# Cross-attention on eight cores: transposed scores of both pairs at the head of a step in two 64-row halves, then all maxima, then values

## The chip, the cores and the metric

One Trainium2 chip, all eight cores, each with its own 4 of the 32 batches and no traffic between cores. The metric is device microseconds of the slowest core for one launch.

## The reference

A post-norm decoder layer in float32: self-attention over 100 tokens with 32 heads of 16, cross-attention of those tokens to a context of 1444 tokens with 8 key/value heads (each shared by 4 query heads), and a gated feed-forward of 1792. The part that is changed is the cross-attention:

```python
x = _rmsnorm(hidden_states, ln_w)
q = jnp.einsum('bqd,hd->bqh', x, wq).reshape(B, Qlen, N_HEADS, HEAD_DIM)
k = jnp.einsum('bkd,hd->bkh', encoder_hidden_states, wk).reshape(B, Klen, N_KV_HEADS, HEAD_DIM)
...
scores = jnp.einsum('bhqd,bhkd->bhqk', q, k) / np.sqrt(HEAD_DIM).astype(np.float32)
attn = jax.nn.softmax(scores.astype(jnp.float32), axis=-1).astype(q.dtype)
out = jnp.einsum('bhqk,bhkd->bhqd', attn, v)
```

## The kernel before

Three stages run one after the other on each core: `encode` (self-attention, the projections of the context, the first maxima; to about 217 us), `attend` (cross-attention, 217 to 485 us) and the feed-forward. A float32 value is kept as a high and a low part, and a product is three products of parts; for scores the parts of query and key are stacked in the contracted rows: 3 x 16 = 48 rows (`STACK`) for one key/value head, called a group.

`attend` works on 8 parts (`PARTS`): 4 batches times 2 halves of the key/value heads. A part has two pairs of groups (`PAIRS`). The tiles `kst` (keys) and `qst` (queries) hold group 0 in rows 0 to 47 and group 1 in rows 48 to 95; rows 96 and 97 of `kst` are ones, and the same rows of `qst` hold the negated maximum of each query's scores, high and low part. A product over all rows is then a score less its maximum, transposed (keys in the output's rows), and ScalarE takes the exponential at once. The 1444 keys are cut into `KT` = 12 tiles of 120 or 121 keys, so there are 96 steps `s` = 12 h + k. In step s TensorE issues, in program order (`step_work`, the loop at L1790): `scores(s, 0)` (2 products of 400 columns, one for each group of pair 0, L1731), two maxima, `scores(s, 1)`, a third maximum, `values(s - 1)` (four fp32 products that write 17 rows each at partitions 0, 32, 64, 96; L1745), and a fourth maximum where there is one. ScalarE's exponentials (L1830) read one PSUM tile for each pair, so `scores(s + 1, p)` waits for the exponential of pair p of step s.

A "maximum" is one of the 38 (`MAXIMA`) pieces of work of the part after the next ones: a product of 128 query columns with 480 or 484 keys (L120) into one of three PSUM banks (`MX`, taken in turn by everything named in `place`), and a VectorE reduction (L1861) that frees the bank. Two of the 38 (L125, three products) take the 32 columns that are left over, for the three key ranges at once. `taken_by(s)` spreads them over the steps: four in the steps to s = 7 (five in s = 0 and 3), then three, and a fourth in the steps with k = 1 and k = 7, with the last in s = 78 (`LEAD` = 5). When the 38 of a part are reduced, VectorE folds them (L1866), TensorE turns the result (`turn`, L1716, in the third place of the step with k = 7), VectorE splits it into high and low part (L1886 to L1893), and SyncE sends 6 rows into `qst` (L105, L106), which the first scores of that part wait for. The last maxima of `encode` belong to part 0; its six rows are issued at the end of `encode`.

Other work between them: `out` (k = 1, turns the output of the part before), and in parts 2, 4 and 6, for the batch that has just ended, `o_turned` (k = 2), `proj` (k = 4), `norm` (k = 6, no bank) and `x2_turned` (k = 7); the others take a bank each. VectorE reads `o_turned` and `x2_turned` twice (high part L1915, low part L1917) before the bank is free. ScalarE also squares the feed-forward's weights (L1844), 42 pieces between steps 8 and 85.

Each engine runs its own instructions in the order written, so a wait holds all that stands behind it.

## Time and profile before

| | |
|---|---|
| time, median of 3 runs (lowest, highest) | 574.16 us (573.84, 575.23) |
| time of the profiled execution | 572.19 us |
| its span on the slowest core | 570.4 us |
| spans of the eight cores | 565.7 to 570.4 us |
| granted TensorE clock, mean of a core | 0.972 to 0.979 |
| TensorE, VectorE, ScalarE, GpSimd busy | 90%, 59%, 51%, 26% |

A busy share is an average over the three stages. Which engine sets the pace of `attend` is read from its steps: the distance from one `scores(s, 0)` to the next, and whether TensorE's records leave gaps between them.

### The profile page before, as it was taken

The page shows a single profiled execution, that of the slowest core. Times are in us where ns is not written, and L with a number is a line of the kernel's source. Part 1 is how long each engine was busy: PE and PEld are TensorE (multiplying, and loading weights), DVE is VectorE, ACT ScalarE, POOL GpSimd, SP SyncE. Part 2 cuts the span into 40 slices and gives each one's busy share as a digit, 9 for nine tenths or more (in the row PEclk, how much of TensorE's full clock was granted, in tenths as well). Part 3 has the DMA queues.
Part 4 walks back from the last instruction along what each step waited for, and adds up shares of the span by engine and source line. Part 5 has one row for each costly group of instructions (what it writes and reads, how often), then busy time and mean ns, then how long its engine had stood idle before and what let it go on. Part 6 is the DMA issues. An engine that isn't in the chain of part 4 may idle for free.

```text
span 570.4 us, 8806 instructions; the slowest of 8 cores (565.7 to 570.4 us)
## 1 busy us (share of the span) xinstructions
PE 514.2 (90%) x3209; PEld 350.9 (62%) x3209; DVE 336.5 (59%) x605; ACT 290.4 (51%) x470; POOL 147.2 (26%) x176
## 2 busy tenths in 40 slices
PE   4979888798898866999999999999999998999992
PEld 4857666577666645555556555555556443898881
DVE  3743364443476672897777878878787500533346
ACT  4302555435344120458776677767777697422222
POOL 1411958866565427111001001010000000000003
PEclk9989999799998996999999999999999999999997
DMA  8771564574762616946448182662611140222201
GB/s 233 180 222 35 155 181 124 153 144 110 120 205 85 106 56 127 94 116 120 90 85 133 57 128 60 119 116 67 121 57 56 39 123 0 78 72 56 55 2 60
DMA packets 35080, 59.02 MB, mean 103 GB/s; under 512 B 9929, under 2 KB 20874, under 8 KB 35034
## 3 DMA queue, kind: packets, MB, share of 16 engines
q1 hardware_dynamic: 29418, 48.18, 39.2%
q10 hardware_dynamic: 5616, 10.23, 6.6%
q8 instruction: 28, 0.46, 0.4%
q14 instruction: 18, 0.15, 0.1%
HBM read 49.10 MB, written 9.19 MB: 102 GB/s over the span
## 4 chain that ended last, share of the span: by engine, by line
PE 51%; DVE 4%; DMA 3%; issue 1%; ACT 1%; POOL 0%; ACTq 0%; DVEq 0%; POOLq 0%
PE c_ps_st L1731 12%; PE c_ps_pv L1745 11%; PE c_ps_mx L120 10%; DMA low_scratch<-c_size_col 3%; PE f_ps_u L1201 2%; PE f_ps_y L1221 2%; PE f_ps_u L1202 2%; PE f_ps_y L1224 2%; PE f_ps_g L1202 2%; PE f_ps_g L1201 2%; PE c_ps_mx L125 2%; PE c_ps_mx L72 1%; PE c_ps_mx L74 1%; DVE c_pmax L1861 1%; PE c_ps_mx L73 1%
## 5 line engine op out<-in xcount | busy, mean ns | idle before, releaser
L1830 ACT ACTIVATE c_prob<-c_ps_st 120x800 f32<-120x800 f32 (+1 forms) x192 | 156.6, 838 | 80.5 <-PE c_ps_st L1731 77.0
L1861 DVE TENSOR_REDUCE c_pmax<-c_ps_mx 128x1 f32<-128x480 f32 (+1 forms) x252 | 150.7, 651 | 33.2 <-PE c_ps_mx L120 32.7
L1745 PE MATMUL c_ps_pv<-c_prob,vaug 120*17 120x400 f32 (+1 forms) x768 | 83.2, 505 | 2.3 <-issue 2.3
L981 POOL TENSOR_TENSOR e_cx_l<-e_cx_f,e_cx_h 128x480 fp32r<-128x480 f32 (+1 forms) x48 | 61.2, 1284 | 26.8 <-ACT e_cx_h L752 25.8
L1731 PE MATMUL c_ps_st<-c_qst,kst 128*120 128x400 f32 (+1 forms) x144 | 40.8, 374 | 0.2
L1731 PE MATMUL c_ps_st<-qst,kst 128*120 128x400 f32 (+1 forms) x144 | 40.5, 362 | 0.0
L1731 PEld LDWEIGHTS c_ps_st<-c_qst,kst 128*120 128x120 f32 (+1 forms) x144 | 22.4, 182 | 26.5 <-issue 12.6
L1989 POOL CAST gate_h<-c_stage 128x512 fp32r<-128x512 int32 x12 | 7.3, 612 | 117.8 <-DMA c_stage<-gate 117.8
L120 PE MATMUL c_ps_mx<-kst,c_qst 96*128 96x480 f32 (+3 forms) x108 | 37.5, 399 | 0.1
L1731 PEld LDWEIGHTS c_ps_st<-qst,kst 128*120 128x120 f32 (+1 forms) x144 | 24.2, 182 | 18.0 <-issue 15.3
L752 ACT CAST e_cx_h<-e_cx_f 128x480 fp32r<-128x480 f32 (+1 forms) x36 | 21.4, 599 | 26.0 <-PE e_ps_v L634 26.0
L1285 ACT ACTIVATE f_act_g<-f_ps_g,f_gs 128x400 f32<-128x400 f32 (+2 forms) x17 | 9.1, 536 | 46.0 <-PE f_ps_g L1202 45.9
L1745 PEld LDWEIGHTS c_ps_pv<-c_prob,vaug 120*17 120x17 f32 (+1 forms) x768 | 12.8, 95 | 30.0 <-issue 17.1
L1312 DVE SCALAR_TENSOR_TENSOR f_hid<-f_ps_u,f_us,f_act_g 128x400 f32<-128x400 f32 (+2 forms) x17 | 9.5, 560 | 34.0 <-PE f_ps_u L1202 34.0
L936 DVE TENSOR_REDUCE e_pmax<-e_ps_x 128x1 f32<-128x480 f32 (+1 forms) x36 | 22.8, 654 | 8.3 <-PE e_ps_x L120 8.0
L120 PE MATMUL c_ps_mx<-kst,qst 128*128 128x480 f32 (+3 forms) x72 | 26.4, 411 | 0.7 <-DVE x2T_l L1875 0.3
L1844 ACT ACTIVATE c_squares<-c_stage 128x512 f32<-128x512 int32 x42 | 26.3, 625 | 0.0
L632 PE MATMUL e_ps_k<-e_cx_h,e_wkv_h 128*128 128x480 f32 (+1 forms) x48 | 22.5, 469 | 3.2 <-ACT e_vT L762 3.0
L120 PEld LDWEIGHTS c_ps_mx<-kst,c_qst 96*128 96x128 f32 (+1 forms) x108 | 20.1, 188 | 6.9 <-DVE c_pmax L1861 3.3
L826 DVE TENSOR_REDUCE e_smax<-e_ps_s 100x8 f32<-100x800 f32 x16 | 15.8, 986 | 13.0 <-PE e_ps_s L596 13.0
L72 PE MATMUL e_ps_x<-e_xT_h,e_w_h 128*128 128x400 f32 (+1 forms) x48 | 16.9, 352 | 6.0 <-DVE e_w_l L815 4.7
L1221 PE MATMUL f_ps_y<-f_down_h,f_hid_h 128*100 128x512 f32 x56 | 22.2, 396 | 0.0
(223 smaller groups left out, 1073.0 us busy)
## 6 DMA issues: line engine op xcount, KB each, us to landing
e_cx_f<-ctxT SPq DMA_DIRECT2D x32, 240.0 KB, 4.2
kst<-kparts_scratch SPq DMA_DIRECT2D x36, 180.5 KB, 6.4
e_cx_f<-ctxT SPq DMA_DIRECT2D x16, 242.0 KB, 3.9
f_stage<-down SPq DMA_DIRECT2D x14, 256.0 KB, 2.9
c_stage<-gate ACTq DMA_DIRECT2D x13, 256.0 KB, 3.2
c_stage<-up ACTq DMA_DIRECT2D x13, 256.0 KB, 2.9
c_stage<-down ACTq DMA_DIRECT2D x13, 256.0 KB, 2.9
e_stage<-wqkv SPq DMA_DIRECT2D x6, 512.0 KB, 5.9
```

The source lines that it names most:

```text
L72: nc.tensor.matmul(out, ah, bh, start=first and n == 0, stop=False)
L120: return nc.tensor.matmul(out[:, 0:UN[unit]], queries[:, tile * P:(tile + 1) * P], keys[:, U0[unit]:U0[unit] + UN[unit]], start=True, stop ...
L936: nc.vector.reduce_max(pmax[:, pair, tile, unit:unit + 1], scores[:, 0:UN[unit]], AX.X).then_inc(x_read[ring.bank(s)], 1)
L981: nc.gpsimd.tensor_tensor(cx_l[:, n % CX, 0:w], cx_f[:, n % CF, 0:w], cx_h[:, n % CX, 0:w].bitcast(F32), ALU.subtract).then_inc(cx_split, 1)
L1201: nc.tensor.matmul(out, w_high[:, cols], x2T_h[:, c, tokens], start=c == 0, stop=False)
L1202: done = nc.tensor.matmul(out, w_high[:, cols], x2T_l[:, c, tokens], start=False, stop=not low and c == CH - 1)
L1221: nc.tensor.matmul(out, hid_h[:, j % HOLD, tokens], w_high, start=opens, stop=False)
L1731: done = nc.tensor.matmul(ps_st[0:KTN[k], pair, group, 0:REP * SEQ], kst[h % SLOTS][:, pair, K0[k]:K0[k] + KTN[k]], qst[h // HALVES % QB][ ...
L1745: done = nc.tensor.matmul(ps_pv[32 * c:32 * c + VW, 0:REP * SEQ], vaug[0:KTN[k], b, k, GROUPS * part + c, :], prob[0:KTN[k], s % 2, c, :], ...
L1830: nc.scalar.activation(prob[0:KTN[k], s % 2, 2 * pair:2 * pair + 2, :], ps_st[0:KTN[k], pair, :, 0:REP * SEQ], ACT.Exp).then_inc(exp_done[ ...
L1844: nc.scalar.activation(squares[:, :], stage[:, i % STAGES, :], ACT.Square, accum_out=size[:, i - CH:i - CH + 1]).then_inc(squared, 1)
L1861: nc.vector.reduce_max(out, scores, AX.X).then_inc(mx_read, 1)
```

## The change

- Group 1 moves to rows 64 to 111 (`ROW` = 64). Each group has its own two rows of maxima (48, 49 and 112, 113), and its query columns are zero in the other half. `scores` contracts 50 rows of one half for each group, in place of 128 rows.
- The order of a step becomes: scores of both pairs, (turn between them), `out` or `o_turned` and the like, all maxima of the step, values.
- Maxima are always taken over 128 rows (before, parts of the last two batches used 96), with the two leftover ones at the end of a part.
- `LEAD` is 6, and `taken_by` spreads the first 49 maxima over steps 0 to 11: four a step there (five in step 0), then three, and a fourth where k = 0 or 6; the last is in s = 77, and the turn is in the step with k = 6.
- The maxima are split into high and low part before they are turned (two more VectorE instructions ahead of the turn, one fewer behind), and each part's rows go out in 8 DMAs of two rows each.
- The leftover query columns are copied by ScalarE (2 copies a batch) and no longer by 3 DMAs. From the third batch on, 2 DMAs clear the old maxima.
- In `attend`, ScalarE makes the high part of `o_turned` and `x2_turned` for the first three batches, behind the step's two exponentials.
- SyncE waits for the memset of the third key tile (all 128 rows, before 32) ahead of loading it.

```diff
+ROW = 64
+COLS = REP * SEQ
+GROUP_FULL, GROUP_REST = divmod(COLS, P)
...
-MROW_DMAS = 2 * (PAIRS + 1)
+MROW_DMAS = 2 * 2 * 2
...
+    for group in range(2):
+        at = ROW * group + STACK
+        to = queries[at:at + 2, part * PAIRS:(part + 1) * PAIRS, group * COLS:(group + 1) * COLS].bitcast(F32)
         for a in range(PAIRS):
+            first = (group * PAIRS + a) * 2 * GROUP_FULL
+            queue.dma_start(to[:, a, 0:GROUP_FULL * P], rows[first:first + 2 * GROUP_FULL, :].bitcast(F32)).then_inc(loaded, 16)
+            queue.dma_start(to[:, a, GROUP_FULL * P:COLS], rest[a:a + 1, :, group * GROUP_REST:(group + 1) * GROUP_REST].bitcast(F32)
+                            ).then_inc(loaded, 16)
...
-        LEAD = 5
+        LEAD = 6
...
-            if s < KT - LEAD:
-                return MAXIMA + AHEAD + max(0, -(-(s + 1) * (MAXIMA - AHEAD) // (KT - LEAD)))
+            if s < KT:
+                return MAXIMA + AHEAD + max(0, -(-(s + 1) * ((KT + LEAD) * MAXIMA // KT - AHEAD) // KT))
             return min(PARTS * MAXIMA, MAXIMA + -(-(s + 1 + LEAD) * MAXIMA // KT))
...
-            parts = [now[0:1], now[1:2], now[2:3], now[3:]]
+            parts = [[], [], now, []]
...
+                elif h > 1:
+                    sp.wait_ge(k_ones[h], 1)
...
-                pe.wait_ge(nmax_done, h)
+                pe.wait_ge(nsplit_done, h)
...
                 for group in range(2):
-                    done = nc.tensor.matmul(ps_st[0:KTN[k], pair, group, 0:REP * SEQ], kst[h % SLOTS][:, pair, K0[k]:K0[k] + KTN[k]],
-                                            qst[h // HALVES % QB][:, h % HALVES * PAIRS + pair, group * REP * SEQ:(group + 1) * REP * SEQ],
+                    rows = slice(ROW * group, ROW * group + STACK + 2)
+                    done = nc.tensor.matmul(ps_st[0:KTN[k], pair, group, 0:COLS], kst[h % SLOTS][rows, pair, K0[k]:K0[k] + KTN[k]],
+                                            qst[h // HALVES % QB][rows, h % HALVES * PAIRS + pair, group * COLS:(group + 1) * COLS],
                                             start=True, stop=True)
...
+                for kind, at in step_work(s)[2]:
+                    if kind in ("o_turned", "x2_turned"):
+                        highs[kind](at)
...
+                    dve.wait_ge(nmax_done, h)
+                    nc.vector.tensor_copy(nsplit[:, :, 0, :], nmax[:, :].rearrange("p (g t) -> p g t", t=GROUP_FULL)).then_inc(nhigh_done, 1)
+                    dve.wait_ge(nhigh_done, h)
+                    nc.vector.tensor_tensor(nsplit[:, :, 1, :], nmax[:, :].rearrange("p (g t) -> p g t", t=GROUP_FULL),
+                                            nsplit[:, :, 0, :].bitcast(F32), ALU.subtract).then_inc(nsplit_done, 1)
...
-                dve.wait_ge(full, b + 1)
-                nc.vector.tensor_copy(high, turned).then_inc(high_done, 1)
+                if b == BATCH - 1:
+                    dve.wait_ge(full, b + 1)
+                    nc.vector.tensor_copy(high, turned).then_inc(high_done, 1)
                 dve.wait_ge(high_done, b + 1)
                 nc.vector.tensor_tensor(low, turned, high.bitcast(F32), ALU.subtract).then_inc(mx_read, 1)
```

What stands on TensorE in the second and third step of part 2 (k = 1 and 2; L1731 or L1776 scores, L120 or L141 maxima, L1754 or L1799 `out`, L1760 or L1805 `o_turned`, L1745 or L1790 values). Before:

```order
L1731 MATMUL c_ps_st<-c_qst,c_kst 121x400 x2
L120 MATMUL c_ps_mx<-kst,c_qst 128x484
L120 MATMUL c_ps_mx<-kst,c_qst 128x480
L1731 MATMUL c_ps_st<-c_qst,c_kst 121x400 x2
L1754 MATMUL c_ps_mx<-c_ident,c_oT 100x128 x4
L120 MATMUL c_ps_mx<-kst,c_qst 128x480
L1745 MATMUL c_ps_pv<-c_prob,vaug 17x400 x4
L120 MATMUL c_ps_mx<-kst,c_qst 128x484
L1731 MATMUL c_ps_st<-c_qst,c_kst 121x400 x2
L120 MATMUL c_ps_mx<-kst,c_qst 128x480 x2
L1731 MATMUL c_ps_st<-c_qst,c_kst 121x400 x2
L1760 MATMUL c_ps_mx<-c_ident,c_otok 128x100 x4
```

The same place after:

```order
L1776 MATMUL c_ps_st<-c_qst,c_kst 121x400 x4
L1799 MATMUL c_ps_mx<-c_ident,c_oT 100x128 x4
L141 MATMUL c_ps_mx<-kst,c_qst 128x480
L141 MATMUL c_ps_mx<-kst,c_qst 128x484
L141 MATMUL c_ps_mx<-kst,c_qst 128x480
L1790 MATMUL c_ps_pv<-c_prob,vaug 17x400 x4
L1776 MATMUL c_ps_st<-c_qst,c_kst 121x400 x4
L1805 MATMUL c_ps_mx<-c_ident,c_otok 128x100 x4
L141 MATMUL c_ps_mx<-kst,c_qst 128x480
L141 MATMUL c_ps_mx<-kst,c_qst 128x484
L141 MATMUL c_ps_mx<-kst,c_qst 128x480
L1790 MATMUL c_ps_pv<-c_prob,vaug 17x400 x4
```

The maxima, which stood in twos and ones around scores and values, now stand in one run of three behind `out` and behind `o_turned`, so a third maximum takes the bank that the turned rows had.

TensorE around the first turn of `attend` (L1716 and L1717, after L1759 and L1761) in step 7 before and step 8 after. Before:

```order
L1745 MATMUL c_ps_pv<-c_prob,vaug 17x400 x4
L125 MATMUL c_ps_mx<-kst,qrest 96x482 x3
L1731 MATMUL c_ps_st<-qst,kst 120x400 x2
L120 MATMUL c_ps_mx<-c_kst,c_qst 128x484
L120 MATMUL c_ps_mx<-c_kst,c_qst 128x480
L1716 MATMUL c_ps_mx<-c_ident,c_nmax 12x128
L1717 MATMUL c_ps_mx<-c_ident,c_prest 2x96
L1731 MATMUL c_ps_st<-qst,kst 120x400 x2
```

After:

```order
L1790 MATMUL c_ps_pv<-c_prob,vaug 17x400 x4
L1776 MATMUL c_ps_st<-qst,kst 120x400 x2
L1759 MATMUL c_ps_mx<-c_ident,c_nsplit 24x128
L1761 MATMUL c_ps_mx<-c_ident,c_prest 2x96
L1776 MATMUL c_ps_st<-qst,kst 120x400 x2
L141 MATMUL c_ps_mx<-c_kst,c_qst 128x484
L141 MATMUL c_ps_mx<-c_kst,c_qst 128x480 x2
L141 MATMUL c_ps_mx<-c_kst,c_qst 128x484
L1790 MATMUL c_ps_pv<-c_prob,vaug 17x400 x4
```

The two maxima that stood between values and the turn are gone from there; one pair's scores stand there now, and the step's four maxima behind them.

VectorE from the last leftover maximum of a part (`c_prest`) to the end of the split. Before:

```order
L1861 TENSOR_REDUCE c_prest<-c_ps_mx 96x1
L1866 TENSOR_REDUCE c_nmax<-c_pmax 128x12
L1861 TENSOR_REDUCE c_pmax<-c_ps_mx 128x1 x2
L1886 CAST c_mrow_h<-c_ps_mx 12x128
L1887 TENSOR_REDUCE c_nrest<-c_ps_mx 2x32
L1890 TENSOR_TENSOR c_mrow_l<-c_ps_mx,c_mrow_h 12x128
L1891 CAST c_mrest_h<-c_nrest 2x32
L1893 TENSOR_TENSOR c_mrest_l<-c_nrest,c_mrest_h 2x32
```

After:

```order
L1934 TENSOR_REDUCE c_prest<-c_ps_mx 96x1 x2
L1939 TENSOR_REDUCE c_nmax<-c_pmax 128x12
L1941 CAST c_nsplit<-c_nmax 128x4x3
L1943 TENSOR_TENSOR c_nsplit<-c_nmax,c_nsplit 128x4x3
L1963 TENSOR_REDUCE c_nrest<-c_ps_mx 2x32
L1965 CAST c_mrow<-c_ps_mx 24x128
L1966 CAST c_mrest<-c_nrest 2x32
L1968 TENSOR_TENSOR c_mrest<-c_nrest,c_mrest 2x32
```

Two instructions more stand between the last reduction and the turn, and none that VectorE could do while TensorE turns.

## Rows read from the trace of the kernel before

**Rows 1.** The page: busy time of each engine over the whole span

```profile
PE 514.2 (90%) x3209; PEld 350.9 (62%) x3209; DVE 336.5 (59%) x605; ACT 290.4 (51%) x470; POOL 147.2 (26%) x176
```

**Rows 2.** Stretches of parts 1 and 2: each engine's busy us, then granted clock

```profile
264.70:295.50 30.80, 30.80 (x196) 17.51 (x192) 24.40 (x47) 23.85 (x38) 2.61 (x5) 1.00 0.45 89
295.50:330.80 35.30, 35.10 (x216) 20.32 (x212) 28.23 (x55) 24.43 (x39) 3.45 (x7) 1.00 0.53 96
```

**Rows 3.** Timeline of one plain step: start, us, engine, line

```profile
288.42 0.63 PE L1731 MATMUL c_ps_st<-qst,kst 128*120 128x400 f32 x2
288.88 0.59 PE L120 MATMUL c_ps_mx<-kst,c_qst 128*128 128x480 f32 x2
289.08 1.63 ACT L1830 ACTIVATE c_prob<-c_ps_st 120x800 f32<-120x800 f32 x2 [0.73 <-PE c_ps_st L1731]
289.30 1.79 DVE L1861 TENSOR_REDUCE c_pmax<-c_ps_mx 128x1 f32<-128x480 f32 x3 [0.47 <-PE c_ps_mx L120]
289.31 0.53 PE L1731 MATMUL c_ps_st<-qst,kst 128*120 128x400 f32 x2
289.68 0.38 PE L120 MATMUL c_ps_mx<-kst,c_qst 128*128 128x484 f32 x1
289.98 0.87 PE L1745 MATMUL c_ps_pv<-c_prob,vaug 120*17 120x400 f32 x8
290.78 0.62 PE L1731 MATMUL c_ps_st<-qst,kst 128*120 128x400 f32 x2
```

**Rows 4.** Timeline of self-attention's scores, TensorE: 32-row products

```profile
76.60 0.38 PE L634 MATMUL e_ps_v<-e_cx_h,e_wkv_l 128*128 128x480 f32 x1
76.91 0.95 PE L596 MATMUL e_ps_s<-e_kdiag,e_qT 32*100 32x200 f32 x16
77.79 0.47 PE L72 MATMUL e_ps_x<-e_w_h,e_oT_h 128*100 128x512 f32 x1
```

**Rows 5.** Timeline, part 2, k = 1 and 2

```profile
298.32 0.63 PE L1731 MATMUL c_ps_st<-c_qst,c_kst 128*121 128x400 f32 x2
...
300.63 0.42 DVE L1906 TENSOR_TENSOR c_otok<-c_ps_mx,c_rsum 100x256 f32<-100x256 f32 x1
...
301.13 0.49 PE L120 MATMUL c_ps_mx<-kst,c_qst 128*128 128x484 f32 x1
301.46 0.52 PE L1731 MATMUL c_ps_st<-c_qst,c_kst 128*121 128x400 f32 x2
...
303.98 0.57 DVE L1917 TENSOR_TENSOR c_oT_l<-c_ps_mx,c_oT_h 128x400 fp32r<-128x400 f32 x1
304.16 0.63 PE L1731 MATMUL c_ps_st<-c_qst,c_kst 128*121 128x400 f32 x2
```

**Rows 6.** Timeline, part 2: starts of k = 7 (turn, x2_turned) and k = 9

```profile
317.03 0.63 PE L1731 MATMUL c_ps_st<-c_qst,c_kst 128*120 128x400 f32 x2
...
323.70 0.63 PE L1731 MATMUL c_ps_st<-c_qst,c_kst 128*120 128x400 f32 x2
```

**Rows 7.** Timeline, steps without maxima

```profile
464.42 3.15 ACT L1830 ACTIVATE c_prob<-c_ps_st 121x800 f32<-121x800 f32 x4
...
467.42 0.99 PE L1731 MATMUL c_ps_st<-c_qst,kst 128*120 128x400 f32 x4
...
469.14 1.19 PE L1731 MATMUL c_ps_st<-c_qst,kst 128*120 128x400 f32 x4
```

**Rows 8.** Timeline, end of encode: fold, first and last row DMAs, attend's first work

```profile
210.37 0.19 DVE L942 TENSOR_REDUCE e_nmax<-e_pmax 128x12 f32<-128x36 f32 x1
...
212.22 1.56 SPq L105 DMA_DIRECT2D qst<-mrow_h  x2
212.56 0.49 ACT L801 CAST e_xT_h<-e_ps_x 128x400 fp32r<-128x400 f32 x1 [0.52 <-PE e_ps_x L580]
...
215.97 0.62 SPq L106 DMA_DIRECT2D qst<-mrest_l  x1
217.35 0.20 POOL L132 MEMSET c_ident<- 128x128 f32 x1 [6.63 <-POOLq L304]
```

179 lines of the change are left out of this document (110 added, 69 removed).

## The prediction

> **What bounds the kernel now.** I read the page first. TensorE is the busiest engine [rows 1], but that is a mean over three stages, so I went to the stage that the change rewrites. In two parts of `attend` TensorE is busy for all but 0.2 us, at a granted clock of 1.00, while VectorE and ScalarE have a fifth of their time free [rows 2]. An engine that is always "busy" may still be paced by another, so I laid one plain step beside its order in the program [rows 3]. First scores to maxima 0.46 us, two maxima 0.43, second scores 0.37, third maximum 0.30, values 0.80: 2.36 us with no gap. ScalarE's exponentials idled 0.73 us and VectorE's reductions 0.47 us ahead of it, both for TensorE. So a plain step is worth what TensorE's queue is worth, and a microsecond saved there is a microsecond of the total, in the 79 steps with maxima. In the 17 steps after them the balance is another: four exponentials take 3.15 us, 1.58 a step, against steps of 1.72 [rows 7]. Last, the seam between the stages: six row DMAs are issued from 212.22 to 216.59 by SyncE, and the first work of `attend` stands behind them, with GpSimd idle for 6.63 us [rows 8].
>
> **The scores in halves.** The trace has no fp32r product in 64-row halves. Its nearest row is self-attention's scores, 32-row fp32 products on four row groups [rows 4]: 16 passes of 200 columns in 0.88 us. The values' 8 passes of 400 columns on four column groups take 0.80 [rows 3], thus 0.20 for 200 columns on one group, and 16 of them one after another would take 3.2. They ran 3.6 at a time, so row groups do work side by side. Two halves then make 0.185 (twice as fast) to 0.205 out of a pair's 0.37: a step saves 0.33 to 0.37, I take 0.34.
>
> Against it stands one more change of shape in each step: values, halves, full height, where it was values, full height. What a change costs shows twice in rows 3: the scores behind values take 0.46, the others 0.37; the maximum ahead of values takes 0.30, others 0.215. That is 0.09 each. Rows 4 agree on the way in (0.31 less 0.215), and their 0.88 holds 0.08 more than four rounds of 0.20. The added change is thus 0.09 to 0.17; I take 0.14 and a net of -0.20. Plain step 2.16; bounds -0.37 (free change) to 0 (a change that empties the array, below). Times 78 steps: -15.6 us (-29 to 0). The Trainium skill, "TensorEngine Tiling (Array Packing)", section Key Properties, says that a change of tiling mode drains TensorE; the 0.09 in rows 3 agrees with a part of a drain. "TensorE: Matmul & The Clock Gate", section Measured speedup vs the span model, gives 3.07 for four row tiles; by that two halves would make 0.24 of 0.37, and the sum below would be 5 us higher.
>
> The 17 steps without maxima: ScalarE allows at most 0.14 of 1.72; I take 0.1, -1.7 us (0 to -2.4).
>
> **Maxima in one run.** There are three banks. VectorE starts 0.42 after the first product of a run (288.88 to 289.30) and needs 0.60 a piece [rows 3]; with the hand-over the first bank is free about 1.10 after the run's start. A third maximum starts at 0.43 and is not held. A fourth would start at 0.645 and waits 0.45, so it costs 0.67. Before, it stood behind values, where VectorE had had time, and cost 0.33 (301.13 to 301.46) [rows 5]. By `taken_by` 258 maxima fall on 78 steps now, 24 more than three each; before on 79, 21 more. 24 x 0.67 - 21 x 0.33 = +9.2 us (+6 to +10).
>
> **High parts on ScalarE.** `o_turned` takes a bank, and the third maximum behind it needs that bank back. ScalarE begins the step's exponentials 0.66 after its scores begin, with halves about 0.48; two take 1.63; then the cast, 0.49 for 128x400 [rows 8], and VectorE's low part, 0.57 [rows 5]: 3.2, with hand-overs 3.3 us into the step. The third maximum could start at 0.55 + 0.34 + 0.43 = 1.32. So TensorE waits 1.95 us, in six steps (`o_turned` and `x2_turned`, three batches). Before, the `o_turned` step is 2.70, only its own 0.34 over a plain one [rows 5]: the maxima stood ahead of it. At k = 7 and 8 the two steps take 6.67 [rows 6]; less 2 x 2.36, 0.34, the fourth 0.33 and some 0.15 for the turn, 1.1 is wait already. 6 x 1.95 - 3 x 1.1 = +8.4 us (+5 to +10).
>
> **`out` and `proj` ahead of the run.** `out`'s bank is free when VectorE has written `otok`, 0.42 behind a reciprocal that I put at 0.25 by the smallest reductions: 1.8 us into the step, against 1.32 for the third maximum. 0.5 in six steps, less the 0.1 that the step holds now (3.14 - 2.36 - 0.33 - 0.34): +2.5 us (0 to +4). `proj` and its residual I put at the same 0.5, three times: +1.5 (0 to +3).
>
> **The turn.** From the last leftover product VectorE needs 0.2 to see it, 0.65, the fold 0.19 [rows 8] and two more small instructions that I price as the fold, with hand-overs 1.5 us. TensorE comes to the turn after 0.09 + 0.80 + 0.18 + 0.09 = 1.16. That is 0.3 of wait; the turn between two pairs of halves adds two changes, 0.18; and VectorE's split, about 0.9, now stands ahead of a run of four, whose fourth waits 0.3 longer. Before, two maxima covered most of it. +0.5, seven times: +3.5 us (0 to +6).
>
> **The seam.** Eight DMAs for six: the four large ones stay (0.78 each), the small ones at 0.62 go from two to four. +1.24, and the split ends about as late as before: +1.3 us (+1.0 to +1.6), nothing hides it.
>
> **Priced at nothing.** In `attend` the eight issues take 5.6 us and land some 2 us later; six steps or 13 us lie between turn and use, and without that cover TensorE would wait for the rest. The load of the third key tile waits 2.5 us for the memset, with the query sends behind it in SyncE's queue, but part 2's maxima begin in step 8, over 20 us later; without that cover at most 2.5. The queries' loads are 6 for 9, plus 2 clears for two batches. ScalarE's copies of leftover queries (eight of 0.2 to 0.3) lie in its free fifth, except where it squares weights: two exponentials and a square (about 0.8) exceed 2.16 by 0.3, made up in the next step.
>
> **The sum.** -15.6 - 1.7 + 9.2 + 8.4 + 2.5 + 1.5 + 3.5 + 1.3 = +9.1 us. On the profiled execution's 572.19 that is 581.3 (its span, 570.4, would become 579.5); the median of the runs is 2.0 higher, so 583.3 there. Slower by 1.6%.
>
> **Rivals.** (A) Faster: the change of shape is hidden, and halves are worth their full 0.37. Without the first term the sum is +24.7, so the sides change at 0.32 a step, a plain step of 2.04. At 1.99 it ends at -28.9 - 0.7 + 24.7 = -5, 569. For it: TensorE loads weights ahead, and 0.09 may be part of the values' own end. Against it: rows 3 and 4 show the cost each time. Chance 0.10. (C) The waits on banks are half as long, since VectorE starts with a clear queue: 24.7 falls to about 12, the total is -3, 571. Against it: the 0.42 and 0.60 are read, and each engine's order is fixed. Chance 0.07. (D) A change empties the array: a lone product lasts 0.38 where its pitch is 0.215 [rows 3], so 0.16 going in and again coming out eat the 0.34. Plain step 2.34, sum +23, 597. This is what the drain of the skill's tiling page would be at full size. Chance 0.09. (B) The halves don't overlap: the change does not do what it says, scores stay at 0.74 and pay 0 to 0.17 for the change: +26 to +40, 600 to 614. For it: only fp32 products are seen in row groups. Chance 0.07. The forecast keeps 0.67.
>
> **Numbers.** 0.3%, 1.7 us, is about what a measurement can tell from no change. Faster by more: 0.13 (A, half of C); within: 0.06; slower: 0.81. The forecast alone spans 576 to 591. The range goes from 570 (C) to 597 (D), and leaves out A and B.
>
> **What would show it.** Plain steps near 2.16 with four scores in about 0.4 to 0.5 and no gap; if near 2.0, A; 2.34, D. Fourth maxima with TensorE idle 0.4 for VectorE. Gaps of about 2 us in the third steps of parts 2, 4 and 6 and at `x2_turned`, put down to VectorE's low part. Part 1 barely shorter than 30.8, part 2 about 3 longer than 35.3. `attend`'s first work 1.3 later. I am wrong if parts 2 and 4 get shorter.

## The result, and the profile after

| | before | after |
|---|---|---|
| time, median of 4 runs each (lowest, highest) | 574.17 us (573.84, 575.23) | 599.49 us (598.75, 602.91) |
| ratio | | 1.0454, 95% interval 1.0428 to 1.0480 |
| time of the profiled execution | 572.19 us | 600.22 us |
| span of the slowest core | 570.4 us (core 0) | 598.0 us (core 2) |
| spans of the eight cores | 565.7 to 570.4 us | 587.8 to 598.0 us |
| granted clock, mean of a core | 0.972 to 0.979 | 0.944 to 0.963 |

The kernel is 25.3 us slower. The prediction said slower, by 9.1 us, with 597 as its upper end; the result lies outside.

First the page of after, the row that answers to [rows 1]:

```profile
PE 519.9 (87%) x3209; PEld 317.4 (53%) x3209; DVE 334.6 (56%) x607; ACT 288.3 (48%) x484; POOL 147.0 (25%) x176
```

TensorE does as many instructions, and is 5.7 us longer busy, although the scores of the two groups now run beside each other. A busy engine that does less work in more time points at its clock, so I read that next. The stretches of `attend` from one part's first scores to the next (part 7 to the first scores of its last step), in us at their granted clock (1.00 is 2.4 GHz, 0.50 is 1.2 GHz):

| part | 0 | 1 | 2 | 3 | 4 | 5 | 6 | 7 | sum |
|---|---|---|---|---|---|---|---|---|---|
| before, slowest core | 33.3 | 30.8 | 35.3 | 30.9 | 35.3 | 30.8 | 31.4 | 20.8 | 248.7, all at 1.00 |
| after, a core at 1.00 | 38.0 | 30.9 | 39.0 | 30.9 | 39.0 | 30.9 | 33.0 | 19.1 | 260.8 |
| after, slowest core | 42.2 at 0.88 | 30.9 | 44.9 at 0.85 | 30.9 | 43.5 at 0.88 | 30.9 | 34.5 at 0.95 | 19.1 | 276.8 |

The second line is put together from cores that were at 1.00 in that part (core 6 for part 0, core 7 for part 2, core 1 for part 4). Odd parts are the same to 0.1 us on all cores. The slowest core's span of 598.0 is thus 570.4, plus 12.1 of work and waits at full clock, plus 16.0 for the clock, plus 1.3 until its `attend` begins, less 1.8 behind it. The stretches of core 2 that answer to [rows 2] (length, then busy us of TensorE, weight loads, VectorE, ScalarE, GpSimd, then the clock) are:

```profile
274.85:305.75 30.90, 29.60 (x198) 12.39 (x194) 24.45 (x48) 23.12 (x38) 2.46 (x4) 1.00 0.44 84
305.75:350.65 44.90, 39.72 (x218) 16.80 (x214) 27.22 (x54) 24.23 (x41) 3.15 (x6) 0.85 0.44 75
```

In part 1 TensorE now has 1.3 us of waits where it had none, and ends up at the old length: what the halves give, the waits take. A plain step and the one after it, TensorE only, which answers to [rows 3]:

```profile
294.69 0.62 PE L1776 MATMUL c_ps_st<-qst,kst 50*120 50x400 f32 x4
295.24 0.93 PE L141 MATMUL c_ps_mx<-kst,c_qst 128*128 128x480 f32 x3
296.10 0.87 PE L1790 MATMUL c_ps_pv<-c_prob,vaug 120*17 120x400 f32 x8
296.89 0.62 PE L1776 MATMUL c_ps_st<-qst,kst 50*120 50x400 f32 x4
```

Four scores 0.55, three maxima 0.86, values 0.79: 2.20 us, for 2.36. The third step of part 2, which answers to the `o_turned` step of [rows 5]:

```profile
312.06 0.63 PE L1776 MATMUL c_ps_st<-c_qst,c_kst 50*121 50x400 f32 x4
...
312.62 0.56 PE L1805 MATMUL c_ps_mx<-c_ident,c_otok 100*128 100x100 f32 x4
...
312.96 0.68 PE L141 MATMUL c_ps_mx<-kst,c_qst 128*128 128x480 f32 x2
...
314.00 0.50 ACT L1878 CAST c_oT_h<-c_ps_mx 128x400 fp32r<-128x400 f32 x1
314.53 0.57 DVE L1993 TENSOR_TENSOR c_oT_l<-c_ps_mx,c_oT_h 128x400 fp32r<-128x400 f32 x1 [2.04 <-ACT c_oT_h L1878]
...
315.16 0.49 PE L141 MATMUL c_ps_mx<-kst,c_qst 128*128 128x480 f32 x1 [1.52 <-DVE c_oT_l L1993]
...
315.58 1.28 PE L1790 MATMUL c_ps_pv<-c_prob,vaug 121*17 121x400 f32 x8
...
316.79 1.02 PE L1776 MATMUL c_ps_st<-c_qst,c_kst 50*121 50x400 f32 x4
...
317.74 1.57 PE L141 MATMUL c_ps_mx<-kst,c_qst 128*128 128x480 f32 x3
```

Read this from the bracket: the third maximum idled 1.52 us for VectorE's low part, which idled 2.04 us for ScalarE's high part. Behind it the same products take nearly twice as long: values 1.28 for 0.87, four scores 1.02 for 0.63, three maxima 1.57 for 0.93. The second such wait of the part (`x2_turned`, from 333.00) is followed by two whole steps at half clock:

```profile
305.72:312.06 6.34, 5.60 (x39) 2.37 (x35) 4.96 (x11) 4.68 (x9) 0.00 (x0) 1.00 1.08 139
312.06:316.79 4.73, 3.21 (x24) 1.23 (x20) 2.69 (x5) 1.95 (x3) 0.00 (x0) 0.91 0.98 136
316.79:320.04 3.25, 3.25 (x19) 1.45 (x15) 1.51 (x4) 2.17 (x4) 0.00 (x0) 0.61 1.08 185
320.04:333.00 12.96, 11.63 (x70) 5.67 (x66) 8.94 (x22) 6.03 (x10) 1.92 (x4) 1.00 0.18 48
333.00:338.08 5.08, 3.49 (x23) 1.20 (x19) 2.65 (x5) 1.95 (x3) 0.61 (x1) 0.83 0.19 54
338.08:342.00 3.92, 3.92 (x19) 1.46 (x15) 1.79 (x3) 2.17 (x4) 0.00 (x0) 0.50 0.00 2
342.00:345.92 3.92, 3.92 (x19) 1.46 (x15) 1.79 (x3) 1.56 (x2) 0.09 (x1) 0.50 0.21 67
```

The last two are plain steps with TensorE busy throughout, 3.92 us for 2.20: a stretch can be 100% busy and lose 1.72 us a step. On core 7 the same `o_turned` step is followed by 2.21 at clock 1.00. Which core falls where is not fixed: of the 24 stretches of parts 2, 4 and 6 on eight cores, 19 were below 1.00 in this execution (I call each of these a fall), and 5 of part 0's 8.

The remaining waits, as they stand in the trace: at the turn, at a fourth maximum in a run, at the third maximum behind `out`, and at the fourth maximum of the turn's own step, where VectorE is behind by its split.

```profile
291.57 0.28 PE L1759 MATMUL c_ps_mx<-c_ident,c_nsplit 128*24 128x128 f32 x1 [0.22 <-DVE c_nsplit L1943]
...
293.48 0.48 PE L141 MATMUL c_ps_mx<-kst,c_qst 128*128 128x484 f32 x1 [0.32 <-DVE c_pmax L1934]
...
310.85 0.49 PE L141 MATMUL c_ps_mx<-kst,c_qst 128*128 128x480 f32 x1 [0.36 <-DVE c_otok L1981]
...
331.74 0.49 PE L141 MATMUL c_ps_mx<-kst,qst 128*128 128x484 f32 x1 [0.77 <-DVE c_pmax L1934]
```

At the seam, which answers to [rows 8], the eight row DMAs of core 2 begin at 212.56 and the last ends at 217.86, 5.30 us, where the six took 4.37 (212.22 to 216.59). That is 0.93 more. The first scores of the eight cores come at 229.4 to 232.7, before at 228.6 to 231.5, so cores differ among themselves by more than this.

```profile
212.56 0.79 SPq L115 DMA_DIRECT2D qst<-mrow  x1
213.40 0.62 SPq L116 DMA_DIRECT2D qst<-mrest  x1
...
217.29 0.57 SPq L116 DMA_DIRECT2D qst<-mrest  x1
218.62 0.20 POOL L152 MEMSET c_ident<- 128x128 f32 x1 [7.69 <-POOLq L324]
```

### The profile page after: what moved, and what is told of

It is laid out like the page before. It is cut to its first block, busy times and chain, and to the rows that moved or that the text cites. A ratio compares the mean times of both kernels' runs of the same rounds, so it can differ in the third digit from the quotient of the medians.

```text
span 598.0 us, 8834 instructions; the slowest of 8 cores (587.8 to 598.0 us)
## 1 busy us (share of the span) xinstructions
PE 519.9 (87%) x3209; PEld 317.4 (53%) x3209; DVE 334.6 (56%) x607; ACT 288.3 (48%) x484; POOL 147.0 (25%) x176
## 3 DMA queue, kind: packets, MB, share of 16 engines
q1 hardware_dynamic: 28410, 48.19, 37.5%
## 4 chain that ended last, share of the span: by engine, by line
PE 44%; DVE 11%; ACT 4%; issue 3%; POOL 0%; ACTq 0%; DVEq 0%; POOLq 0%
PE c_ps_pv L1790 11%; PE c_ps_mx L141 10%; PE c_ps_st L1776 7%; DVE c_pmax L1934 4%; ACT c_prob L1898 2%; PE f_ps_u L1233 2%; PE f_ps_y L1253 2%; PE f_ps_u L1234 2%; PE f_ps_y L1256 2%; PE f_ps_g L1234 2%; PE f_ps_g L1233 2%; PE c_ps_mx L74 1%; DVE c_prest L1934 1%; PE c_ps_mx L76 1%; PE c_ps_mx L75 1%
## 5 line engine op out<-in xcount | busy, mean ns | idle before, releaser
L1898 ACT ACTIVATE c_prob<-c_ps_st 120x800 f32<-120x800 f32 (+1 forms) x192 | 150.5, 838 | 109.2 <-PE c_ps_st L1776 107.8
L1790 PE MATMUL c_ps_pv<-c_prob,vaug 120*17 120x400 f32 (+1 forms) x768 | 89.9, 542 | 0.3 <-ACT c_prob L1898 0.3
L141 PE MATMUL c_ps_mx<-kst,c_qst 128*128 128x480 f32 (+1 forms) x108 | 38.4, 445 | 8.9 <-DVE c_oT_l L1993 3.1
L141 PEld LDWEIGHTS c_ps_mx<-kst,c_qst 128*128 128x128 f32 x108 | 18.9, 199 | 23.6 <-DVE c_pmax L1934 6.6
L141 PE MATMUL c_ps_mx<-kst,qst 128*128 128x480 f32 (+1 forms) x72 | 26.7, 453 | 4.8 <-DVE c_pmax L1934 2.4
L1776 PE MATMUL c_ps_st<-c_qst,kst 50*120 50x400 f32 (+1 forms) x144 | 26.7, 421 | 2.4 <-ACT c_prob L1898 2.2
L1790 PEld LDWEIGHTS c_ps_pv<-c_prob,vaug 120*17 120x17 f32 (+1 forms) x768 | 13.0, 97 | 29.0 <-issue 17.8
L1776 PEld LDWEIGHTS c_ps_st<-c_qst,kst 50*120 50x120 f32 (+1 forms) x144 | 11.9, 181 | 30.8 <-issue 15.2
L1776 PEld LDWEIGHTS c_ps_st<-qst,kst 50*120 50x120 f32 (+1 forms) x144 | 11.3, 191 | 27.3 <-issue 27.3
L1776 PE MATMUL c_ps_st<-qst,kst 50*120 50x400 f32 (+1 forms) x144 | 25.0, 421 | 0.0
```

Of the source, the lines that this page charges most:

```text
L141: return nc.tensor.matmul(out[:, 0:UN[unit]], queries[:, at:at + P], keys[:, U0[unit]:U0[unit] + UN[unit]], start=True, stop=True)
L1776: done = nc.tensor.matmul(ps_st[0:KTN[k], pair, group, 0:COLS], kst[h % SLOTS][rows, pair, K0[k]:K0[k] + KTN[k]], qst[h // HALVES % QB][ro ...
L1790: done = nc.tensor.matmul(ps_pv[32 * c:32 * c + VW, 0:REP * SEQ], vaug[0:KTN[k], b, k, GROUPS * part + c, :], prob[0:KTN[k], s % 2, c, :], ...
L1898: nc.scalar.activation(prob[0:KTN[k], s % 2, 2 * pair:2 * pair + 2, :], ps_st[0:KTN[k], pair, :, 0:REP * SEQ], ACT.Exp).then_inc(exp_done[ ...
```

## The experiments

All but the fourth and the last start from the changed kernel. They ran in four groups (of four, four, four and two kernels, in the order below), each beside runs of the kernel before, whose medians were 570.86, 571.39, 574.54 and 571.26 us; ratios are to those. "At 1.00" is the length of a part on cores whose clock stayed at 1.00, in the order of the parts, so that work and waits can be told from the clock; where no core stayed at 1.00 (part 4 in the third experiment, part 2 in the fourth), the other one of these two parts is put in its place. The expectations count part 7 further than I do here: their 21.7 is my 19.1, their sums are 2.6 more for kernels with halves, and their times from the last scores to the end begin 0.6 us later in kernels with halves. My theory after the result was that the order of a step makes waits, and that the waits then cost the clock; the rival was that the halves themselves (a product that uses fewer rows) cost the clock.

### The high parts back on VectorE (e1_high_on_vector)

```diff
-                for kind, at in step_work(s)[2]:
-                    if kind in ("o_turned", "x2_turned"):
-                        highs[kind](at)
...
-                if b == BATCH - 1:
-                    dve.wait_ge(full, b + 1)
-                    nc.vector.tensor_copy(high, turned).then_inc(high_done, 1)
+                dve.wait_ge(full, b + 1)
+                nc.vector.tensor_copy(high, turned).then_inc(high_done, 1)
```

> The changed kernel with one part undone: VectorE casts the high part of o_turned and x2_turned again, ScalarE does not. Theory (gaps of about 2 us in TensorE's work cost their own length and then bring the granted clock down to 1.2 GHz for some steps): in parts 2, 4 and 6 the wait of the third maximum falls from about 1.5 to 0.9 us and the clock of these parts, 0.85 to 1.00 now by core, is 1.00 on nearly all cores; part 2 takes 37 to 38 us on every core where it took 39.0 to 44.9; the total falls by 10 to 16 us to 584 to 590. Rival (the products in halves bring the clock down, the gaps only cost their length): the clock of parts 2, 4 and 6 stays below 1.00 on most cores and the total falls by 3 to 5 us.

Measured: 584.18 us (582.36 to 585.14), ratio 1.0223 (1.0189 to 1.0257). At 1.00: 38.0, 30.9, 37.6, 30.9, 37.5, 30.9, 32.0, 19.1, sum 256.9, for 260.8. Within `attend` up to its last steps the clock is 1.00 but for part 2 of cores 2 and 6, so 2 of 24 stretches fell in place of 19. Both falls begin 24.3 to 24.4 us into the part, behind the wait of 0.76 at the fourth maximum of the turn's step (at 23.9), and none behind a wait for the turned rows. The third maximum behind `o_turned` still waits, 0.81 us in place of 1.52:

```profile
305.47 0.57 DVE L1989 TENSOR_TENSOR c_oT_l<-c_ps_mx,c_oT_h 128x400 fp32r<-128x400 f32 x1
...
306.09 0.48 PE L141 MATMUL c_ps_mx<-kst,c_qst 128*128 128x480 f32 x1 [0.81 <-DVE c_oT_l L1989]
```

The move to ScalarE is worth 3.9 us of waits, and more than that through the clock. The halves were all there in this kernel, so the rival is weakened. The slowest core of this run, 5, has its loss behind that: 93.8 us from the first scores of the last step to the end, where cores without a pause there take 88.4 to 88.6.

### Products at full height (e2_full_height)

```diff
-                    rows = slice(ROW * group, ROW * group + STACK + 2)
+                    rows = slice(0, P)
```

The other group's query columns are zero there, so each product is the same.

> The changed kernel with scores contracting all 128 rows again (the other half's query rows are zero), in the same order. Theory (gaps bring the clock down): plain steps go from 2.20 to about 2.36, parts 1, 3 and 5 from 30.9 to about 32.8, and the clock of parts 0, 2, 4 and 6 still falls on most cores; the total rises by 8 to 14 us to 608 to 614. Rival (the halves bring the clock down): the clock is 1.00 in all parts on all cores, and the 12 us so won cancel the 12 us lost, about 600. If halves brought nothing at all, plain steps stay at 2.20.

Measured: 601.86 us (601.29 to 603.91), ratio 1.0543 (1.0508 to 1.0578). At 1.00: 39.6, 32.6, 40.8, 32.6, 40.7, 32.6, 34.3, 20.8, sum 274.0. The halves are thus worth 13.2 us of TensorE's work, about 0.17 in a plain step (2.37 for 2.20). The clock still falls, with no half product in the kernel: parts 2 and 4 take 42.3 at 0.96 on most cores. In the changed kernel they go from 0.96 down to 0.85.

### The fourth maximum behind values (e3_fourth_behind)

```diff
-            parts = [[], [], now, []]
+            parts = [[], [], now[0:3], now[3:]]
```

> The changed kernel with the fourth and fifth maximum of a step behind values, where the kernel before had the fourth; the rest of the run stays ahead of values. It adds one change between full height and columns in 24 places and takes the wait for a bank away there. Theory (a fourth maximum in a run costs 0.67 us, behind values about 0.35 to 0.45): part 0 at clock 1.00 goes from 38.0 to about 35 us and its clock, 0.88 to 1.00 by core, stays at 1.00 more often; part 1 falls by about 0.5; the total falls by 5 to 10 us to 590 to 595. Rival (the wait is only moved, since VectorE is behind anyway): total within 2 us of 599.5.

Measured: 588.45 us median (lowest 584.62), ratio 1.0279 (1.0224 to 1.0334). At 1.00: 34.3, 29.9, 37.7, 29.9, 37.7, 29.9, 32.5, 19.1, sum 251.0. Moving 24 fourths out of the run is worth 9.8 us, 0.41 each; by the forecast's prices (0.67 in a run, 0.33 behind values) it would have been 8.2. Falls stay where the long waits stay: parts 2 and 4 take 39.2 at 0.96 on most cores; four cores also fell in part 0 (38.1 at 0.91 on two).

### The kernel before, its maxima in one run (e4_before_one_run)

```diff
-            parts = [now[0:1], now[1:2], now[2:3], now[3:]]
+            parts = [[], [], now, []]
```

> The kernel before with one part of the change alone: all maxima of a step in one run ahead of values, behind both pairs' scores and whatever else the step holds. Scores stay at full height, the casts on VectorE. Theory (the order alone brings the waits for banks): plain steps stay at 2.36, a fourth maximum costs 0.67 for 0.33, o_turned and x2_turned wait about 0.9, out and proj 0.3 to 0.5; parts 1, 3 and 5 rise by about 1 us, part 0 by 3 to 4, part 2 by about 3; the clock stays at 1.00 since no gap passes 1 us; total 586 to 590. Rival (the order costs little and the loss is all in ScalarE's casts, halves and row DMAs): 574 to 577. Second rival (gaps of 0.5 us also bring the clock down): clock under 1.00 in part 0 and part 2, over 592.

Measured: 590.20 us (589.70 to 591.05), ratio 1.0334 (1.0303 to 1.0365). At 1.00: 36.7, 32.5, 38.7, 32.5, 38.7, 32.5, 34.2, 20.8, sum 266.6 for 248.7. One line of order, and nothing of the halves, costs 17.9 us; part 2 fell to 0.96 on all eight cores (40.2 us), which I had not expected: the longest waits there are 0.81 and 0.91 us, and the falls begin 28.3 to 28.8 us into the part, behind the second. This and the second experiment give the whole account at clock 1.00: order +17.9; the rest of the change at full height (casts on ScalarE, the new spread, the earlier turn, the split) 274.0 - 266.6 = +7.4; halves -13.2; together +12.1.

### The changed kernel again

No edit, in the second group, on another chip.

> The changed kernel as it is, on the chip of the runs beside it, since which parts lose the clock differed by core. Theory (gaps of 1.5 us and more bring the clock down where they happen to come close enough together): at clock 1.00 the parts take again 38.0, 30.9, 39.0, 30.9, 39.0, 30.9, 33.0 and 21.7 us, the sum of the parts is then 263 to 264, and the slowest core loses another 8 to 16 us in parts 0, 2, 4 and 6 at a clock of 0.85 to 0.96; ratio to the kernel before 1.035 to 1.05. Rival (the clock falls were that one chip's): all parts at 1.00 and a ratio of 1.025.

Measured: 595.33 us (595.14 to 595.45), ratio 1.0424 (1.0407 to 1.0442). The lengths at 1.00 are the same. Of the 24 stretches of parts 2, 4 and 6, 20 fell, on other cores than before; part 0 was at 1.00 on all cores, where five had fallen in the first profile. So a fall is likely where a long wait is, not certain, and the time at full clock is the part that repeats. The size of the loss differs too: the slowest core, 1, lost 7.4 us to the clock in `attend`, and some 4 us behind it, where it took 92.9 us from the first scores of the last step to the end, for 88.2 to 89.3 on cores without a fall there.

### Two maxima ahead of values, casts on VectorE (e5_vector_two_ahead)

```diff
-            parts = [[], [], now, []]
+            ahead = 2 if maxima_of(s) or k == 1 and h > 0 or h % HALVES == 0 and h > 0 and k in (2, 4, 7) else 3
+            parts = [[], [], now[0:ahead], now[ahead:]]
...
-                parts[1] = parts[1] + [("turn", maxima_of(s))]
+                parts[2] = parts[2] + [("turn", maxima_of(s))]
```

with the edit of the first experiment.

> The changed kernel with its waits taken out one by one: casts of o_turned and x2_turned on VectorE, fourth maxima behind values, and only two maxima ahead of values where a turn, out, o_turned, proj or x2_turned also takes a bank; the turn stands behind both pairs' scores and two maxima. Halves and LEAD = 6 stay. Theory (waits for banks and the clock they cost are the whole loss, the halves are worth 0.16 us a step): part 0 about 33.5 to 34.5, parts 1, 3 and 5 29.0 to 29.5, parts 2 and 4 33.5 to 35, part 6 about 30, part 7 21.7, clock 1.00 everywhere; 10 to 12 us less than the kernel before, ratio 0.98. Rival (the added changes of shape, 0.1 to 0.2 in about 40 more places, and VectorE being behind anyway eat it): ratio 0.99 to 1.01.

Measured: 568.09 us (566.40 to 569.38), ratio 0.9937 (0.9916 to 0.9958): 0.6% faster than the kernel before. At 1.00: 34.3, 29.4, 34.3, 29.4, 34.3, 29.4, 30.3, 19.1, sum 240.5, 8.2 less than before. Of the `o_turned` step nothing waits any longer; the third maximum comes behind values, when VectorE has let go of the bank:

```profile
301.12 0.69 PE L141 MATMUL c_ps_mx<-kst,c_qst 128*128 128x480 f32 x2
301.38 0.57 DVE L1988 CAST c_oT_h<-c_ps_mx 128x400 fp32r<-128x400 f32 x1 [0.29 <-PE c_ps_mx L1806]
...
301.74 0.87 PE L1791 MATMUL c_ps_pv<-c_prob,vaug 121*17 121x400 f32 x8
301.99 0.57 DVE L1990 TENSOR_TENSOR c_oT_l<-c_ps_mx,c_oT_h 128x400 fp32r<-128x400 f32 x1
...
302.62 0.49 PE L141 MATMUL c_ps_mx<-kst,c_qst 128*128 128x480 f32 x1
```

Parts 1 to 7 are at 1.00 on all cores. The time gained is 3.3 us and not 8.2: on the slowest core, 2, part 0 fell to 0.91 (38.2 us, +3.9), and from the first scores of the last step to the end it took 92.6 us, for 90.4 on the slowest core of before. The last two experiments look at that end.

### The same order, casts on ScalarE (e6_scalar_two_ahead)

> The same order, but with the high parts of o_turned and x2_turned on ScalarE as in the changed kernel. Theory (the cast on ScalarE comes 1 us later than VectorE's and holds the bank so much longer, in any order): the third maximum behind values still waits about 0.8 us there, parts 2 and 4 are 1 to 2 us longer than with VectorE's casts, all else the same, the clock mostly 1.00; total 3 to 6 us more. Rival (it was only the place of the third maximum, the cast on ScalarE is free once values fill the gap, and VectorE gains 0.56 us): parts 2 and 4 as long or up to 1 us shorter, total within 1 us or less.

Measured: 571.37 us (569.89 to 572.97), ratio 1.0002 (0.9987 to 1.0016). At 1.00: 34.3, 29.4, 35.6, 29.4, 35.6, 29.4, 31.1, 19.1, sum 243.9. ScalarE's casts cost 3.4 us in this order too, as in the other (3.9). Parts 2, 4 and 6 stay at 1.00, with waits of 0.71 to 0.79 us behind `o_turned`; part 0 fell to 0.91 on three cores.

### Halves in the old order (e7_halves_old_order)

```diff
-            parts = [[], [], now, []]
+            parts = [now[0:1], now[1:2], now[2:3], now[3:]]
```

with the edit of the first experiment. The maxima stand between the scores, so each step changes between halves and full height twice more.

> Halves with the order of the kernel before in each step (scores, two maxima, scores, third maximum, values, fourth), casts on VectorE. It has two more changes between halves and full height in a step, and no run of maxima. Theory (a change of shape costs 0.09 to 0.14): plain steps 2.20 + 0.2 to 0.3 = 2.4 to 2.5, parts 1, 3 and 5 31.5 to 32.5, parts 2 and 4 36 to 37, clock 1.00; total 3 to 12 us over the kernel before. Rival (changes are nearly free and only the waits cost): plain steps 2.2, ratio 0.98 to 0.99. Second rival (a change empties the array, 0.16 and more on each side): plain steps 2.6 and over.

Measured: 588.91 us (588.15 to 589.35), ratio 1.0314 (1.0297 to 1.0331). At 1.00: 37.7, 33.4, 36.9, 33.4, 37.0, 33.4, 31.3, 19.1, with the clock at 1.00 in all of these parts on all cores. One step, TensorE only:

```profile
291.83 0.44 PE L1776 MATMUL c_ps_st<-qst,kst 50*120 50x400 f32 x2
292.20 0.70 PE L141 MATMUL c_ps_mx<-kst,c_qst 128*128 128x480 f32 x2
292.83 0.45 PE L1776 MATMUL c_ps_st<-qst,kst 50*120 50x400 f32 x2
293.21 0.48 PE L141 MATMUL c_ps_mx<-kst,c_qst 128*128 128x484 f32 x1
293.63 0.87 PE L1790 MATMUL c_ps_pv<-c_prob,vaug 120*17 120x400 f32 x8
294.42 0.44 PE L1776 MATMUL c_ps_st<-qst,kst 50*120 50x400 f32 x2
```

This step is 2.59 us with no wait, 0.39 over the 2.20 of the new order: 0.19 to 0.20 for each of the two changes added. I had expected 2.4 to 2.5; it is the price of the second rival. It also gives the price of a half: two scores take 0.37 and four in a row 0.55, so the second pair adds 0.18, half of the 0.37 of a pair at full height. The halves overlap fully, and a change into or out of halves costs as much as a pair saves. So the halves pay only with the scores of both pairs together, which is what pushed the maxima into one run.

### The waits filled with work (e8_waits_filled)

The changed kernel, in the six steps with `o_turned` or `x2_turned` of the first three batches:

```diff
+            again = [taken(s)[1] for s in range(STEPS) if any(kind in ("o_turned", "x2_turned") for kind, _ in step_work(s)[2]) and len(taken(s)) > 1]
...
+                for _ in range(6 if n in again else 0):
+                    scores_to_reduce(nc, ps_mx[:, bank, :], qst[b % QB][:, at, :], qrest[b % QB][:, at, :], kst[h % SLOTS][:, pair, :],
+                                     tile, unit)
                 scores_to_reduce(nc, ps_mx[:, bank, :], qst[b % QB][:, at, :], qrest[b % QB][:, at, :], kst[h % SLOTS][:, pair, :],
                                  tile, unit).then_inc(mx_full, 1)
```

> The changed kernel, with one edit: in the six steps that hold o_turned or x2_turned of the first three batches, the product of the second maximum is issued seven times in place of once, into its own bank, and VectorE is told after the last. The results stay the same. Six repeats take about 6 x 0.205 = 1.23 us, and stand where TensorE waits 1.5 us for VectorE's low part. Theory 'waits lower the clock': TensorE has no long pause left there, so parts 2, 4 and 6 run at a granted clock of 1.00 on all or nearly all cores, 39.0, 39.0 and 33.0 us, and the slowest core loses the 5 to 10 us that they held in the changed kernel beside it: about 586 to 590 us. Part 0, whose waits are not filled, may still fall. Rival 'the halves lower the clock' (what TensorE does in the plain steps, not its pauses): the clock falls as before, parts 2 and 4 at 40.5 to 45, 593 to 600 us. Second rival, 'the clock sees the work, however useless': the repeats themselves cost time at clock 1.00, and parts 2, 4 are 40.2 instead of 39.0.

Measured: 591.47 us (590.56 to 592.59), ratio 1.0290 (1.0265 to 1.0315), for 1.0424 and 1.0454 of the changed kernel. The eight products below are two maxima and six repeats; the wait behind them is 0.20 us, for 1.52, and the third maximum still comes 3.10 us into the step (309.50 less 306.40; 315.16 less 312.06 without the repeats):

```profile
306.40 0.63 PE L1781 MATMUL c_ps_st<-c_qst,c_kst 50*121 50x400 f32 x4
...
307.30 2.00 PE L141 MATMUL c_ps_mx<-kst,c_qst 128*128 128x480 f32 x8
...
309.50 0.48 PE L141 MATMUL c_ps_mx<-kst,c_qst 128*128 128x480 f32 x1 [0.20 <-DVE c_oT_l L1998]
...
310.70 0.63 PE L1781 MATMUL c_ps_st<-c_qst,c_kst 50*121 50x400 f32 x4
```

At 1.00 every part has its old length (38.0, 30.9, 39.0, 30.9, 39.0, 30.9, 33.0), and of the 24 stretches 4 fell, for 19 and 20. Six products whose results are thrown away, in each of six waits, made the kernel some 7 us faster (16.9 us over before in its group, where the unedited kernel is 23.9 over in the second). The unedited kernel was not run in this group. This is the experiment that shows the cause: halves, order and the time of each part at 1.00 are the same, and the six long waits are gone. Where the falls begin says the same. In both runs of the changed kernel they begin 9.5 to 11.5 and 29.5 to 33.5 us into parts 2, 4 and 6, behind the two long waits. The four that are left begin 24.7 to 25.1 us into the part, behind the wait of the turn's step, which was not filled; on core 3 in part 2:

```profile
325.27 0.68 PE L141 MATMUL c_ps_mx<-kst,qst 128*128 128x484 f32 x1 [0.77 <-DVE c_pmax L1939]
325.88 1.54 PE L1795 MATMUL c_ps_pv<-c_prob,vaug 120*17 120x400 f32 x8
```

The time is above the 586 to 590 expected: of the two slowest cores, 0 fell in parts 4 and 7 (41.6 at 0.92 and 24.8 at 0.95), and 1 in parts 0 and 4 and behind `attend`.

### The steps without maxima, and the spread of the maxima

Three kernels made from the one with two maxima ahead. The first (e9_ends_filled) issues the half products of pair 1 twice in the steps without maxima:

```diff
-                for group in range(2):
+                for group in (0, 1, 0, 1) if pair == 1 and not taken(s) else range(2):
```

> e5_vector_two_ahead with one edit: in the steps without maxima (from s = 78 on) the two half products of pair 1 are issued twice, with the same result. In e5 ScalarE sets the pace there (four exponentials in 3.03 us), TensorE waits 0.2 to 0.3 a step, and the first 10 us of the feed-forward run at a granted clock of 0.66 to 0.83, which costs about 1.7 to 3.4 us. Theory 'waits lower the clock': the two extra products of 0.14 fill the 0.2 to 0.3, the feed-forward starts at 1.00, and the ratio to before goes from 0.9937 to 0.988 to 0.991. Rival 'it is the last wait' (2.04 us ahead of the last values, which stays): the clock falls as before, ratio 0.993 to 0.996.

Measured: 569.66 us (568.41 to 571.06), ratio 0.9915 (0.9885 to 0.9945). That overlaps the 0.9937 (0.9916 to 0.9958) of the kernel without it. Part 7 got 1.1 us longer on a core at 1.00 (20.1), and took 24.4 to 25.8 at 0.90 to 0.94 on cores 1, 3, 5, 6 and 7. There TensorE stood still for 2.5 to 4.4 us near the end of the part; on cores 1, 3, 5 and 7 it waited for ScalarE, which waited 4.06 to 4.51 us for something that the profile only calls remote. Inconclusive on its question: the falls stand in part 7 in place of the first products of the feed-forward. The edit is not shown to be why, since the kernel of the experiment before, in the same group and without it, has such waits of ScalarE too (2.71 to 3.34 us on cores 0, 1, 6 and 7). The rival (the last wait does it) is taken up below.

The second (e10_spread_as_before) spreads the maxima as before the change:

```diff
-        LEAD = 6
+        LEAD = 5
...
-            if s < KT:
-                return MAXIMA + AHEAD + max(0, -(-(s + 1) * ((KT + LEAD) * MAXIMA // KT - AHEAD) // KT))
+            if s < KT - LEAD:
+                return MAXIMA + AHEAD + max(0, -(-(s + 1) * (MAXIMA - AHEAD) // (KT - LEAD)))
```

> e5_vector_two_ahead with one edit: the maxima are spread over the steps as before the change (LEAD = 5 and its rule for the first steps: five in steps 0 and 3, four to step 7, then three; the turn in the step with k = 7), so three maxima fewer stand in part 0 and one step more holds maxima at the end. Between e4 and e2 the new spread cost part 0 2.9 us, with all maxima in one run. Theory 'crowded steps': part 0 falls from 34.3 to 32 to 33 us at clock 1.00, the last part rises from 21.7 to about 22.2, and 1 to 2 us are gained: ratio 0.990 to 0.993. Rival: with two maxima ahead of the scores the fourths are already free, only three products of 0.2 move elsewhere, and the ratio stays at 0.993 to 0.995.

Measured: 571.75 us median (lowest 569.25), ratio 0.9960 (0.9932 to 0.9988). Part 0 is 33.2 to 34.4 at 1.00 on all cores, about 0.7 less; but parts 2, 4 and 6 are 35.2, 35.2 and 31.4, for 34.3, 34.3 and 30.3, as the turn falls together with `x2_turned` again. The sum is 243.3, for 240.5 with the new spread, which is thus worth keeping.

The third has both edits.

> Both edits, of e9_ends_filled and of e10_spread_as_before, on e5_vector_two_ahead. If both theories hold, the gains add: ratio 0.985 to 0.989, about 564 us on this chip. If neither does, 0.993 to 0.995. If only the clock of the feed-forward answers, 0.988 to 0.991.

Measured: 570.52 us (569.14 to 571.87), ratio 0.9922 (0.9897 to 0.9948). The gains do not add; these three and the kernel they start from lie between 0.9915 and 0.9960, with intervals that overlap or nearly do.

### The flag without its round trip

At the end of `attend` the engines branch on a flag. VectorE folds the squares of the weights into a column (`size_col`), SyncE sends it to memory and reads it back as a row (`size_row`), and VectorE makes `low_flag` of it, for which TensorE's last values wait. In the kernel with two maxima ahead, core 2:

```profile
461.29 0.34 SPq L1717 DMA_DIRECT2D low_scratch<-c_size_col  x1
475.39 0.24 SPq L1719 DMA_DIRECT2D c_size_row<-low_scratch  x1
477.42 0.27 DVE L2026 TENSOR_REDUCE c_size_most<-c_size_row 1x1 f32<-1x128 f32 x1 [16.16 <-DMA c_size_row<-low_scratch]
```

The flag comes 16.4 us after the column, and TensorE idles 2.04 us for it; seven of the eight cores take 91.9 to 93.7 us from the first scores of the last step to the end. The edit takes the flag from one partition and leaves out the test of the other 127, so it prices the trip and is no kernel to keep:

```diff
-                    sp.dma_start(size_scratch, size_col[:, :]).then_inc(size_out, 16)
-                    sp.wait_ge(size_out, 16)
-                    sp.dma_start(size_row[:, :], size_scratch.rearrange("p one -> one p")).then_inc(size_in, 16)
...
-                dve.wait_ge(size_in, 16)
-                nc.vector.reduce_max(size_most[:, :], size_row[:, :], AX.X).then_inc(size_most_done, 1)
+                dve.wait_ge(size_col_done, 1)
+                nc.vector.reduce_max(size_most[:, :], size_col[0:1, :], AX.X).then_inc(size_most_done, 1)
```

> e5_vector_two_ahead without the round trip of the flag: VectorE takes the flag from the first partition's largest square alone, SyncE neither sends the 128 values out nor reads them back. It leaves out the other 127 partitions of that test; the flag has the same value here. In e5 the column is sent at 461.3, comes back at 477.4 on core 2, and TensorE idles 2.04 us ahead of the last values; behind it the clock stands at 0.66 for 10 us. Theory 'the flag holds the end': that wait and that fall go, 91.1 to 92.0 us from the last scores to the end become 87.6 to 88, and the ratio goes from 0.9937 to 0.986 to 0.989. Rival 'the last part itself lowers the clock' (ScalarE's pace leaves TensorE short waits in each step): the feed-forward still begins below 1.00, only 1 to 2 us are gained, ratio 0.990 to 0.992.

> The kernel before, with the same edit and the same part left out. On core 0 TensorE idles 2.33 us ahead of the last values, with the flag at 483.2; on three cores the flag is there ten us before. Theory 'the flag holds the end': the slowest cores gain 1 to 2 us, ratio 0.9965 to 0.9985. Rival: the flag was just in time before, the slowest core has its time elsewhere, ratio 0.9985 to 1.001; then the flag is a price of the faster last part alone.

Measured, with two maxima ahead: 564.62 us (563.40 to 566.54), ratio 0.9886 (0.9866 to 0.9906). From the first scores of the last step to the end it is 88.2 to 88.6 us on all eight cores, and the feed-forward begins at 1.00 on all of them. The steps before it still have their short waits for ScalarE, so those do not lower the clock here, and the flag does. On the kernel before: 570.18 us median (lowest 569.04), ratio 0.9983 (0.9974 to 0.9992), 88.4 to 88.8 us on all cores where 88.4 to 90.4 stood. With the trip out of both, two maxima ahead of values are thus at 0.990 (564.62 of 570.18). The flag was already the last thing to arrive on the slowest cores of before; the faster `attend` gets, the longer TensorE waits for it.

## Why the prediction was wrong in size

**What bounds the kernel: right.** A microsecond of TensorE's queue was a microsecond of the part: 2.20 for 2.36 in a plain step, and every wait of the rows above shows in the length of its part.

**The waits: right in sum.** The forecast had 9.2 + 2.5 + 1.5 + 3.5 + 8.4 = 25.1 us for fourths, `out`, `proj`, the turn, and the turned rows. Measured at clock 1.00 they are 17.9 + 7.4 = 25.3 (fourth and second experiment). Moving the fourths out of the run is worth 9.8, where the forecast's prices give 8.2. The mechanism at `o_turned` is the one told, in the same order of engines: the third maximum comes 3.10 us into the step, for 3.3, and waits 1.52, for 1.95. I had put all of that wait down to ScalarE; 3.9 us are ScalarE's, and the rest is the order's, since 0.81 remains with the casts on VectorE. The turn waits 0.22 (0.3 told), the third maximum behind `out` 0.36 (0.5), the fourth 0.32 (0.45), and the fourth in the turn's step 0.77 (0.3 over the 0.45 told).

**The halves: right in kind, too high by 4.1 us.** I had -15.6 - 1.7 = -17.3 and they gave -13.2: 11.1 in the steps with maxima, and 2.1 in those without (from the first scores of step 79 to those of step 95, 28.15 for 30.25 at full height). The overlap was right (0.185 for a pair; 0.18 measured). The step that missed is "The added change is thus 0.09 to 0.17; I take 0.14": in the new step the scores take 0.18 more than two pairs of halves (0.55 less 2 x 0.185) and the three maxima 0.21 more than their columns (0.86 less 3 x 0.215), together 0.39 for the 0.18 that I read in [rows 3], so the added one is 0.21. I had read the price of a change from the two that I saw, with a range from them, where 0.19 to 0.20 each is what the kernel with halves in the old order shows with its step of 2.59 us. The Trainium skill, "TensorEngine Tiling (Array Packing)", section Key Properties, says a change of tiling mode drains TensorE; the trace agrees that a change costs, at 0.19 to 0.20 us into or out of halves, as much as a pair of them saves, where one between full height and values cost 0.09 in [rows 3].

One working is off beside this: two halves at 0.24 would save 0.26 a step in place of 0.34, which raises the sum by 6 us in 78 steps and not by 5; the 0.18 to 0.185 measured excludes that price.

**The clock: missing, 16.0 us of the slowest core.** This is the step that put the result out of the range. "Priced at nothing" looked at DMAs, ScalarE and queues, and the whole sum was made at the clock of 1.00 that stood in [rows 2]. But the same text foretold six waits of 1.95 us on an engine that had at most 0.2 us without work in each of the two parts of [rows 2], and did not ask what its clock would do behind them. A wait has a second price, on top of the wait's own length, up to 6.0 us in a part (core 6, part 4: 45.0 for 39.0). The Trainium skill, "TensorE: Matmul & The Clock Gate", section A second HAM failure mode: psum-queue depth-cycling, tells of a kernel whose engine idles briefly between groups of products as it cycles through PSUM banks, and pays by swinging between the two clock levels. The trace agrees: waits of 1.52 us on a bank, then 0.61 and 0.50. A rival that was missing is one or two steps at half clock behind each of the six waits: at 1.72 us a step, an estimate made after the result, 10 to 21 us over the 583.

**The seam and the last steps.** The seam is 0.93 for 1.24. From the first scores of step 79 to those of step 95 it is 28.15 us for 30.6, 2.4 less, for the 1.7 told; but I had not seen that the flag arrives last on the slowest cores, so on such a core that gain turns into a wait: on core 0 the pause ahead of the last values went from 2.33 to 4.38 us, and the products behind it ran at half clock:

```profile
504.69 0.28 DVE L2029 TENSOR_REDUCE c_size_most<-c_size_row 1x1 f32<-1x128 f32 x1 [18.50 <-DMA c_size_row<-low_scratch]
505.00 0.14 DVE L2031 TENSOR_SCALAR low_flag<-c_size_most 1x1 int32<-1x1 f32 x1
506.15 1.53 PE L1790 MATMUL c_ps_pv<-c_prob,vaug 120*17 120x400 f32 x8 [4.38 <-DVE low_flag L2031]
```

On core 2, the slowest, the flag took some 5 us less and was there in time, before the last scores. Five of the eight cores took 91.5 to 94.9 us from the first scores of the last step to the end, and the three with no pause there 88.3 to 88.6; no term of the forecast held that.

**The rivals.** A wanted plain steps near 2.0, D near 2.34: the 2.20 excludes both. B falls with 0.55 us for four scores. C, waits half as long, falls with 25.3. D and B gave 597 and 600 to 614, near the measured time, by mechanisms that did not occur.

**The sum again.** -13.2 + 25.3 + 0.9 = +13.0 at clock 1.00, for +9.1; and 16.0 for the clock on the slowest core. The lengths told for the parts were right where the clock was: part 1 at 30.9 ("barely shorter than 30.8"), part 2 at 39.0 on core 7 ("about 3 longer" than 35.3, it is 3.7).

**What stays open.** Why one core falls and its neighbour does not with the same waits was not found. Whether halves make a fall more likely or deeper was not settled either: full-height products with the same waits fell in 16 of 24 stretches, to 0.95 or 0.96, halves in 19 and 20, to 0.85 to 0.96. Nor is there a length of wait that decides: with one of 0.91 all eight cores fell in part 2 of the fourth experiment and none in part 4. Why SyncE needs 6 to 17 us between sending the flag's column and reading it back, at a DMA share of 0.02 to 0.03, was not tried.

## What to carry to other kernels

Price a wait on TensorE twice, once for its length and once for the clock behind it, above all where it had none before: here 25.3 us of waits brought 16.0 us more within `attend` on the slowest core of one execution, and 7.4 on that of another. When products of different shape share a step, count the changes of shape first (0.19 to 0.20 each, into or out of halves, here) and group by shape; then place what needs a bank so that its reader has had time, which here meant two maxima ahead of values and the others behind them, at 0.9937 (0.9916 to 0.9958) of the time before. And look at the end of the stage that gets faster: with the flag's round trip out of the way the same kernel, which then leaves out most of the flag's test, is at 0.9886 (0.9866 to 0.9906).

## What the runs showed of the hardware

- The granted clock of single cores fell to 0.50 behind waits of 1.52 us within `attend`, and plain steps then took 3.92 us for 2.20 with TensorE busy throughout. Of the 24 stretches of parts 2, 4 and 6, 19 and 20 fell where the wait at `o_turned` was 1.52 us, 16 with the same waits at full height, 2 where it was 0.81 (first experiment), 4 where it was 0.20 (filled), 8 with waits of 0.81 and 0.91 (fourth experiment), and none with 0.71 to 0.79 (casts on ScalarE, two ahead). All six falls in these stretches of the first and the filled kernel began behind another wait, of 0.76 to 0.77 us.
- Products that nobody reads can shorten a kernel: six in each of six waits, 1.0290 for 1.0424 and 1.0454, on another chip than these two.
- Two fp32r products of 400 columns on separate 64-row halves take 0.18 us together, for 0.37 one after the other; the scores or maxima behind a change into or out of halves take 0.18 to 0.21 more, those behind or ahead of a change between full height and the values' shape about 0.09.
- A column of 128 values sent to memory and read back took 10 to 19 us until VectorE had it, mostly between the two issues of SyncE.
- SyncE's row DMAs of the seam cost 0.57 to 0.84 us each to issue, whether they carry one row (before) or two (after).
